# Six buffers for overflow weights, and stores of y issued by ScalarE

### What does this kernel compute?

```python
h = layernorm(x) * (1 + ca) + sa
x = x + ga * mixer(h)                 # state x_t = A_bar * x_(t-1) + B u_t; y = C x_t + D u_t + biases
h = layernorm(x) * (1 + cb) + sb
probs = sigmoid(h @ router_w.T + expert_bias)
top_w, top_idx = top_k(probs, 8);  top_w = 2.5 * top_w / sum(top_w)
routed = sum over e of (silu(h @ w_gate[e].T) * combine[:, e]) @ w_down[e].T
shared = silu(h @ w_gate_shared.T) @ w_down_shared.T
x = x + gb * (routed + shared)
```

### What was edited?

The overflow weights get six buffers: three where they were, three in the places that the late combine rows will take. The first six are loaded ahead of the steps, the fifth and sixth once all sorted rows are transposed. The stores of y move from SyncE's program to ScalarE's, where each stands behind the silu two steps on and ahead of the next copy. The three late combine loads move from steps 20, 25 and 30 to 26, 28 and 30. Some semaphores are merged as well (`bias_part`, `bn_done`, `mv_done`, `y_row8_done`).

```diff
-XIN, WOG, ZB, YST = 10, 3, 3, 4
+XIN, WOG, ZB, YST = 10, 6, 3, 4
         def w_extra(over, b):
-            at = A_CB + (over % WOG * BLK + b) * 2 * P
-            return arena[:, at:at + 2 * P]
+            s, cols = over % WOG, slice(b * 2 * P, (b + 1) * 2 * P)
+            if 1 <= s <= RING:
+                return cb[:, s - 1, cols]
+            return cb_late((1, None, None, None, 2, 0)[s])[:, cols]
...
             sp.wait_ge(gated, BODY * (DRAIN_TURN + 1))
+            sp.wait_ge(zg_done, SH_GROUPS)
             for o in range(WOG):
+                if o == RING + 1:
+                    sp.wait_ge(xg_turned, XT_GROUPS)
                 load_extra(o)
...
                 if over < EXTRA_GROUPS and AT_OVER[over - WOG] <= n:
                     load_extra(over)
                     over += 1
-                sp.wait_ge(y_kept, n + 1)
-                full, o = STEPS[n]
-                row = full * BLK * P if o is None else X_BASE + o * BLK * P
-                sp.dma_start(y_rows[row:row + BLK * P, :].rearrange("(b j) h -> j b h", b=BLK),
-                             y_stage(n).rearrange("p (b h) -> p b h", b=BLK)).then_inc(y_stored[n % YST], 16)
-                if n in (20, 25, 30):
-                    pair = (n - 20) // 5
+                if n in (26, 28, 30):
+                    sp.wait_ge(yg_done, SH_GROUPS + n + 1)
+                    pair = (26, 30, 28).index(n)
                     load_combine(first + pair, pair, True)
...
+            def store_y(m):
+
+                act.wait_ge(y_kept, m + 1)
+                full, over = STEPS[m]
+                row = full * BLK * P if over is None else X_BASE + over * BLK * P
+                act.dma_start(y_rows[row:row + BLK * P, :].rearrange("(b j) h -> j b h", b=BLK),
+                              y_stage(m).rearrange("p (b h) -> p b h", b=BLK)).then_inc(y_stored[m % YST], 16)
+
...
             for m in range(XGROUPS):
                 if m + 2 < XGROUPS:
                     block_silu(m + 2)
+                if m > 0:
+                    store_y(m - 1)
                 keep_y(m)
+            store_y(XGROUPS - 1)
```

More of the change, by code:

```diff
@@ L351, in adaln_layer @@
         bias_hl_ready = sem("bias_hl_ready")
-        bias_part = sem("bias_part")
         mixer_weights = sem("mixer_weights")
-        bn_done = [sem(f"bn_done{n}") for n in range(2)]
-        mv_done = [sem(f"mv_done{n}") for n in range(2)]
+        ln_part = [sem(f"ln_part{n}") for n in range(2)]
         var_ready = [sem(f"var_ready{n}") for n in range(2)]
@@ L408, in adaln_layer @@
         y_moved = sem("y_moved")
-        y_row8_done = sem("y_row8_done")
         y_idx_ready = sem("y_idx_ready")
@@ L981, in ln_stats @@
                     last = dve.bn_stats(bn[:, n, t, :], x_sb[:, t, :])
-                last.then_inc(bn_done[n], 1)
-                dve.wait_ge(bn_done[n], g + 1)
+                last.then_inc(ln_part[n], 1)
+                dve.wait_ge(ln_part[n], 2 * g + 1)
                 for t in range(g * GT, (g + 1) * GT):
                     last = dve.bn_aggr(mv[:, n, t, :], bn[:, n, t, :])
-                last.then_inc(mv_done[n], 1)
-                dve.wait_ge(mv_done[n], g + 1)
+                last.then_inc(ln_part[n], 1)
+                dve.wait_ge(ln_part[n], 2 * g + 2)
                 if n == 1:
@@ L1043, in mixer_gate @@
                 dve.tensor_tensor(bias_sum[:, :], rows_sb[:, O_BC:O_BC + H], rows_sb[:, O_BD:O_BD + H],
-                                  ALU.add).then_inc(bias_part, 1)
+                                  ALU.add).then_inc(mod_read, 1)
                 dve.wait_ge(proj_loaded, 16)
@@ L1049, in mixer_gate @@
                 dve.tensor_tensor(wd_g[:, :], proj_sb[:, O_WD:O_WD + H], ga, ALU.mult).then_inc(mixer_weights, 1)
-                dve.wait_ge(bias_part, 1)
+                dve.wait_ge(mod_read, 5)
                 dve.tensor_tensor(bias_g[:, :], bias_sum[:, :], ga, ALU.mult).then_inc(mixer_weights, 1)
@@ L1315, in y_rows_found @@
                     last = dve.max(y_row8[:, q, :], rows_of[:, q, :])
-                last.then_inc(y_row8_done, 1)
-                dve.wait_ge(y_row8_done, 1)
+                last.then_inc(row8_done, 1)
+                dve.wait_ge(row8_done, len(PARTS) + 1)
                 dve.tensor_scalar(y_idx[:, :, :], y_row8[:, :, :], -1.0, None, ALU.add).then_inc(y_idx_ready, 1)
```

### What does the profiler show before the change?

How to read it: one execution, slowest core, us unless ns; L and a number is a source line. 1 busy time by engine, 2 the same in 40 slices (tenths; PEclk the granted TensorE clock), 3 DMA queues, 4 the chain that set the end, 5 groups by cost and what they waited for, 6 DMA issues and landing times.

```text
span 447.5 us, 6422 instructions
## 1 busy us (share of the span) xinstructions
PE 368.9 (82%) x1875; PEld 300.1 (67%) x1875; DVE 339.3 (76%) x716; ACT 275.2 (61%) x387; POOL 227.2 (51%) x251
## 2 busy tenths in 40 slices
PE   6676877999999999973794856847789899998982
PEld 5355665888878777753694856846767676766662
DVE  4998879888788999826794666525368997997885
ACT  3238934877877777851562444315368798987881
POOL 2689218878877778892000000000045888887850
PEclk9889999999999999995898899869899999999998
DMA  7800186999998877932478998896769999998962
GB/s 213 318 0 1 55 223 194 267 278 264 270 252 242 215 215 218 294 93 87 139 202 221 262 257 265 244 301 188 205 172 231 198 220 218 212 219 187 196 155 71
DMA packets 66673, 90.23 MB, mean 202 GB/s; under 512 B 8274, under 2 KB 47378, under 8 KB 66644
## 3 DMA queue, kind: packets, MB, share of 16 engines
q1 hardware_dynamic: 62404, 81.49, 67.7%
q0 software_dynamic: 4096, 8.40, 7.9%
q10 hardware_dynamic: 144, 0.00, 0.0%
HBM read 74.52 MB, written 15.34 MB: 201 GB/s over the span
## 4 chain that ended last, share of the span: by engine, by line
PE 31%; POOL 22%; DVE 13%; DMA 10%; issue 8%; SPq 7%; ACT 6%; POOLq 0%; DVEq 0%; ACTq 0%
POOL arena L725 12%; PE ps L1542 11%; PE ps L1555 6%; POOL w_lo L687 5%; PE ps L1688 5%; PE ps L1705 4%; DMA arena<-experts 4%; SPq L535 4%; DVE ps L1103 3%; PE ps L1564 3%; DVE g_lo L1109 3%; DMA arena<-combine_scratch 2%; DMA x_sb<-x 2%; DVE arena L1067 1%; DMA expert_rows<-wmod_sb 1%
## 5 line engine op out<-in xcount | busy, mean ns | idle before, releaser
L725 POOL DMA_INDIRECT arena<-expert_rows,y_idx x64 | 63.0, 984 | 142.9 <-DMA expert_rows<-proj_sb 125.0
L846 ACT ACTIVATE ps<-ps 128x1024 f32<-128x1024 f32 x80 | 80.7, 1008 | 35.5 <-PE ps L1542 33.8
L1109 DVE TENSOR_TENSOR g_lo<-ps,g_hi 128x1024 fp32r<-128x1024 f32 x81 | 98.3, 1213 | 1.3 <-ACT g_hi L859 1.3
L859 ACT ACTIVATE g_hi<-ps 128x1024 fp32r<-128x1024 f32 x81 | 82.5, 1019 | 11.5 <-DVE ps L1103 11.5
L717 POOL DMA_INDIRECT dispatched<-xn,row_idx x64 | 61.9, 967 | 35.1 <-DVE row_idx L1166 18.2
L1103 DVE TENSOR_TENSOR ps<-ps,arena 128x1024 f32<-128x1024 f32 x44 | 54.1, 1230 | 15.3 <-ACT ps L846 9.5
L1542 PE MATMUL ps<-h_hi,w_hi 128*128 128x512 f32 x162 | 53.5, 411 | 7.9 <-DVE g_lo L1109 6.8
L687 POOL TENSOR_TENSOR w_lo<-w_raw,w_hi 128x384 fp32r<-128x384 f32 x52 | 52.3, 1028 | 10.8 <-ACT w_hi L876 10.6
L1555 PE MATMUL ps<-g_hi,w_hi 128*128 128x512 f32 x162 | 51.0, 396 | 3.9 <-ACT g_hi L859 3.8
L1564 PE MATMUL ps<-g_lo,w_hi 128*128 128x512 f32 x162 | 51.1, 397 | 0.8 <-DVE g_lo L1109 0.8
L1542 PE MATMUL ps<-h_hi,w_lo 128*128 128x512 f32 x162 | 51.0, 396 | 0.0
(11 more groups left out here) (213 smaller groups left out, 635.7 us busy)
## 6 DMA issues: line engine op xcount, KB each, us to landing
arena<-combine_scratch SPq DMA_DIRECT2D x88, 256.0 KB
w_raw<-experts SPq DMA_DIRECT2D x35, 384.0 KB, 6.2
h2T<-combine_scratch SPq DMA_DIRECT2D x48, 256.0 KB
arena<-experts SPq DMA_DIRECT2D x64, 128.0 KB, 3.1
xn<-combine_scratch SPq DMA_DIRECT2D x24, 256.0 KB
expert_rows<-work SPq DMA_DIRECT2D x18, 256.0 KB, 3.9
expert_rows<-wmod_sb SPq DMA_DIRECT2D x9, 256.0 KB, 5.6
expert_rows<-proj_sb SPq DMA_DIRECT2D x9, 256.0 KB, 3.3
```

The source lines that it names most:

```text
L725: pool.indirect_dma_start(out=y_back(n, n + 1), out_offset=None, in_=y_rows[:, :], in_offset=bass.IndirectOffsetOnAxis(ap=y_idx[:, q, k:k ...
L846: act.activation(slot(z), slot(z), ACT.Silu).then_inc(silu_done, 1)
L859: act.activation(g_hi[:, k % RING, :].rearrange("p (b n) -> p b n", b=2), slot(z), ACT.Copy).then_inc(hi_ready, 1)
L1109: dve.tensor_tensor(g_lo[:, k % RING, :].rearrange("p (b n) -> p b n", b=2), slot(z), g_hi[:, k % RING, :].bitcast(F32).rearrange("p (b n) ...
```

### How fast was the old version?

| | |
|---|---|
| median of 3 runs | 452.84 us (449.71 to 453.89) |
| profiled execution | 449.28 us, span 447.5 us |
| busy: PE, DVE, ACT, POOL | 82%, 76%, 61%, 51% |
| TensorE idle before L1688 until an overflow load | 27.9 us |
| overflow loads (L535) | x64, 128.0 KB, 3.1 us to landing |
| y stores from `work` / `wmod_sb` / `proj_sb` | x18 / x9 / x9, 256.0 KB, 3.9 / 5.6 / 3.3 us to landing |

### What did the forecast say?

The prediction took SyncE's issue order to bound the block steps, then transfers, ending near 309 us instead of 325. The gain of 16 us, passed on whole, gave 435 us, range 427 to 447.

### Did it help?

Change in run time: -4.3%.

The kernel takes 430.3 us (426.39 to 432.79, 10 runs) where the kernel before, on the same chip, takes 449.46 us (446.16 to 453.89): a ratio of 0.9567, 95% interval [0.9527, 0.9607]. The profiled execution has a span of 428.2 us; it was 447.5.

A forecast was written before the change was run, and what follows sets the result against it.

The forecast's parts named there:

- SyncE's time: Sparse block steps: with stores off SyncE, ten overflow loads at 4 us, 10 for reloads and combine rows end near 290.
- the next limit: Sparse block stage: 25.5 MB of transfers at 282 GB/s per full share, 95 us at 0.95, end near 309.
- the gain on the steps: Sparse block stage ends near 309 where it was 325: 16 us, up to 20 if loads slip ahead of 214.
- ScalarE as the payer: Block steps: silu 0.58, copy 0.60 and store about 0.5 make 1.7 us per step, just under TensorE's 1.79.
- The way to the other side: Block steps: stores land slowly among weight loads, ScalarE waits, 3.2 us a step, kernel 460 us; slower by over 1%: 0.04.
- Passed on whole: After the block steps: GpSimd's gather of y runs nearly back to back to the end, so the 16 us gain stays whole.

### Why was the prediction right, and which of its steps missed?

**The main cause.** SyncE issued overflow weights, weight reloads and stores of y one after the other, and the 36 block steps waited for it. Shown by a run of the kernel before in which only SyncE's register loads and address sums for the overflow loads were taken away, with all bytes, buffers and waits kept: 434.55 us in place of 450.12. The transfers themselves got no cheaper in it (issue 612 ns and landing 3.6 us in the median, for 543 ns and 3.1 us). The change frees the same order in another way. It takes 36 stores out, and with them 14.3 us that SyncE stood waiting for copies of y, and it asks for six of 16 groups without waiting for a step, in place of three. The last group is issued at 284.13 us in place of 308.76, and the last copy of y starts at 303.20 in place of 324.15.

**That both parts were wanted** was not said; the prediction added them into one sum of SyncE's time. Neither brings its full gain without the other. With six buffers and the stores left to SyncE the kernel took 447.21 us (0.9889 of before), as ScalarE then waited 56.4 us for stores stuck behind the loads. With the stores moved and three buffers kept it took 442.56 us (0.9839), as TensorE still waited 20.6 us for weights; 13 groups, not ten, had to wait for a buffer to be read and be issued between the steps. Together it is 0.9567.

**SyncE's time** was put at 4 us for each of ten groups, and its end near 290 us. The groups came 5.2 us apart, reloads among them, with 0.4 us of waiting in all, and the last combine rows were handed over at 292.6. The end was right within 3 us. The prediction then made the transfers the next limit, and that is the step that failed.

**The step that failed: the size and the nature of the next limit.** The prediction divided 172 GB/s by a share of 0.61 and 245 by 0.87, took the 282 GB/s as what full share can move, and got transfers that end near 309 us at best. The kernel after moves 320 GB/s at a share of 1.05 from 237 to 300 us. The rate read while the transfers waited for requests was no ceiling: the kernel before with fixed addresses moved 298 GB/s over the same stretch from a single queue. Nor was their volume the next limit. With 17 weight reloads halved in the kernel after, which at 320 GB/s would have given 10 us, the rate fell to 260 GB/s, the last copy of y moved from 303.20 to 302.50, and the kernel took 426.54 us, 4 us less by the ratios. What remains is SyncE's order with the landings behind it. That is argued from the trace: SyncE waited 0.4 us for another engine from 214 us to its last issue, and the chain of the kernel after from 252 to 281 us is made of its queue almost without a gap (start us, us, what):

```profile
261.76 0.59 SPq L467
...
263.30 0.55 SPq L534
...
264.08 0.55 SPq L534
...
264.86 0.54 SPq L534
...
265.66 0.54 SPq L534
...
266.25 0.60 SPq L467
```

A run of the kernel after with overflow transfers of half size took 417.02 us, but its issues were shorter as well as its bytes fewer (333 ns in place of 543), and with the run of halved reloads beside it the issues are the better reading. No run shortened the issuing of the kernel after alone, so how the 13 us split between shorter issues and shorter landings stays open.

So the gain on the steps was 21 us where 16, or up to 20, was forecast, and the kernel took 430.3 us for a forecast of 435. The direction was earned, by the count of SyncE's time. That the size came so near is in part luck: a ceiling that was no ceiling put the end at 309, and SyncE's order, the landings behind it and the waits for two late stores put it at 303.20. Some of the gain also came through the granted clock (0.94 for 0.88 from 237 to 300 us), which the prediction did not count and no run separates.

On the issuing engine the Trainium skill, page "DMA: Bandwidth & Descriptors", section "Issuing engines are not separate DMA queues", says that starting transfers from several engines saves only the sequencer's time of starting them, which it calls usually small beside the transfer itself. This case's traces agree for the single transfer (543 ns to issue, 3.1 us to landing, in the kernel before; and one queue reached 298 GB/s). Added up over one queue that time was still the bound: 2.9 us for four transfers of 128 KB, and 5.2 to 6.4 us from group to group with all that stands between them.

**ScalarE as the payer** was right in direction and too dear: a store took 0.37 us of its queue in the median, not 0.5, and ScalarE went on waiting for TensorE ahead of 35 of its 36 silus and 33 of its 36 copies, 0.3 us each while the steps ran undisturbed.

**The way to the other side**, stores so slow to land that ScalarE waits at most steps, did not happen in the kernel after: 5.3 us of waits for stores from `work`, two of them. It did appear with six buffers and the stores left to SyncE, where the order of one queue delayed the stores, not the mixing of two. Near the end of the steps of the kernel after there is one long piece of this kind, 10.43 us for a store issued at 290.50, while SyncE handed over two reloads and six combine transfers of 256 KB within 6 us (287.06 to 292.62). That they caused it is argued from the times, and was not tried.

**"Passed on whole"** was nearly right. The first gather of y moved from 329.94 to 308.71 us, 21.2 us, but the span shrank by 19.3. Part went at the start of the dense pairs. The first 12 matmuls before and then after, each from its chain, and the stretch of them in the kernel after:

```profile
324.80 3.08 PE ps L1542 x12
```

```profile
303.85 5.50 PE ps L1551 x12
```

```profile
303.00:309.40 6.40, 5.55 (x13) 4.39 (x14) 1.23 (x1) 1.63 (x3) 0.69 (x1) 0.50 0.36 106
```

The granted clock of this stretch is 0.50, the 1.2 GHz level, where the kernel before had 1.00 from 324.8 to 328 us. Ahead of it TensorE had stood idle 2.2 us and 1.9 us, while the last gates and copies of y held it up. Such a gap does not settle the clock by itself: with the reloads halved TensorE stood idle 2.6 us at the same place, the clock stayed at 1.00 and the 12 matmuls took 3.08 us. In the kernel after it cost 2.4 us, and the weight split of GpSimd that stands between the gathers starts 18.5 us earlier (323.01 for 341.54), not 21. The Trainium skill, page "TensorE: Matmul & The Clock Gate", section "What's actually happening", has the same two levels, the lower one for an idle array.

### What carries over to other kernels?

Where one queue issues loads and stores for a stage whose steps wait for them, add up that engine's time for a step, register loads and address sums included, before the bytes: here a group of loads was due every two steps and took 6.4 us from one to the next, against 3.6 us of TensorE's work for two steps. Try more buffers for the loads and stores from another queue together; here each alone let the other's wait show (1.1% and 1.6%, together 4.3%). Do not take a rate per share of busy transfer engines for a ceiling while the issuing engine is behind (282 GB/s was read, 320 reached); look for a stretch that is full, or take bytes away with the issues kept.

### What was not expected of the hardware?

- The time to issue one transfer went with how it is cut and not with its bytes: 543 ns for an overflow transfer of 128 KB (128 partitions of two pieces of 512 bytes), 333 ns for 64 KB (one piece each), but 590 and 591 ns in the median for a reload of 384 KB and of 192 KB, one piece for each partition in both. Taking away half a transfer can thus also relieve the engine that issues it, and an experiment on bytes has to watch for that.
- The share of the transfer engines can exceed 1: 1.05 at 320 GB/s over 63 us.
- Transfers from run-time addresses cost the queue its register loads as well. Without them, the groups of four came 5.4 us apart in place of 6.4, though each issue took longer (612 ns for 543), and the kernel was 15.6 us faster.
